# Between two layers: last product handed over by tiles, own queries from masked weights

## What was changed

- The last product of block 1 goes, tile by tile, alternately into two banks, and VectorE adds and measures each tile as it comes. The normalised tiles of block 1 are announced one by one.
- The transposes of block 0's normalised rows stand ahead of that product instead of behind it.
- Own queries: GpSimd multiplies the query weights with the four factors (early, at layer 0), and TensorE sums four products over all 1,024 turned tokens. The 8 products that picked own normalised rows, ScalarE's copy of them, the two transposes back and VectorE's add of the bias at step 9 are gone; GpSimd sums own normalised rows and adds the bias.
- The query split stands ahead of both convolutions; the first convolution stands behind the last key split, the second ahead of the ring's first turn (item 8). GpSimd's two clears (of `va[1]` and `qslot[1]`) stand behind its first and second split of peaks.

```diff
@@ VectorE
+            def last_rows(bank):
+                for j in range(BT):
+                    row = x_of[1](j)
+                    dve.wait_ge(S["m2_ready"], 2 + j)
+                    v.tensor_tensor(row, row, ps[:, 3 if j % 2 else bank, tile(j)], ALU.add).then_inc(S["m2_kept"], 1)
+                    dve.wait_ge(S["m2_kept"], 2 + j)
+                    link(v.bn_stats(st[:, 1, j, :], row))
+                    ins = v.bn_aggr(mv[:, 1, j, :], st[:, 1, j, :])
+                ins.then_inc(S["l_var"], 1)
...
             split_rest(0, 0, "k_hi_kept", ps[:, 1, :], k_parts, blk(0), "k_parts_kept")
+            split_rest(0, 1, "q_hi_kept", ps[:, 0, OWN:2 * OWN], q_parts, slice(0, OWN), "q_parts_kept")
+            split_rest(1, 0, "k_hi_kept", ps[:, 1, :], k_parts, blk(1), "k_parts_kept")
             convolve(0)
-            split_rest(0, 0, "q_hi_kept", ps[:, 0, OWN:2 * OWN], q_parts, slice(0, OWN), "q_parts_kept")
-            split_rest(1, 1, "k_hi_kept", ps[:, 1, :], k_parts, blk(1), "k_parts_kept")
-            convolve(1)
...
             for item in RING_START:
+                if item == ("turn", 0):
+                    convolve(1)
                 ring_work(*item)
@@ TensorE
-            def last(bank, src, weights, ready):
+            def last(bank, src, weights, ready, other=None):
                 for j in range(BT):
+                    if other and j >= 2:
+                        pe.wait_ge(S["m2_kept"], j)
                     for fc in range(FC):
-                        ins = mm(ps[:, bank, tile(j)], ...
+                        ins = mm(ps[:, other if other and j % 2 else bank, tile(j)], ...
-                ins.then_inc(S[ready], 1)
+                    if other or j == BT - 1:
+                        ins.then_inc(S[ready], 1)
...
+            def normed_turned(s):
+                for j in range(BT):
+                    pe.wait_ge(S["l_n"], s + 1 + (j if s else 0))
+                    ins = nc.tensor.transpose(ps[:, (0, 7)[s], tile(j)], stage[:, s, tile(j)], ident)
+                ins.then_inc(S["l_t_psum"], 1)
...
-                    pe.wait_ge(S["picked"], CHUNKS)
-                    for i in range(OT):
-                        for c in range(CHUNKS):
-                            n = OT * c + i
-                            ins = mm(ps[:, 0, tile(i)], stage[:, n // BT, tile(n % BT)], picked_ident[:, tile(c)],
-                                     start=c == 0, stop=c == CHUNKS - 1)
-                    ins.then_inc(S["own_psum"], 1)
-                    turn(7, lambda j: stage[:, 1, tile(j)]).then_inc(S["l_t_psum"], 1)
-                    pe.wait_ge(S["own_ready"], 1)
-                    mm(ps[:, 0, OWN:2 * OWN], wcol("q"), x3_own, start=True, stop=True).then_inc(S["lq_ready"], 1)
+                    pe.wait_ge(S["m2_kept"], 1 + BT)
+                    normed_turned(1)
+                    pe.wait_ge(S["picked"], 2 * CHUNKS)
                     pe.wait_ge(S["l_t_kept"], 2)
+                    for c in range(CHUNKS):
+                        ins = mm(ps[:, 0, OWN:2 * OWN], own_wq[:, tile(c)], x3_t[:, c * OWN:(c + 1) * OWN], start=c == 0,
+                                 stop=c == CHUNKS - 1)
+                    ins.then_inc(S["lq_ready"], 1)
                     pe.wait_ge(S["k_parts_kept"], 1)
                     mm(ps[:, 1, :], wcol("k"), x3_t[:, blk(1)], start=True, stop=True).then_inc(S["lk_ready"], 1)
...
-            for units in TAIL:
-                for u in units:
-                    unit(*u)
+            for u in [*TAIL[0], *TAIL[1]]:
+                unit(*u)
+            normed_turned(0)
+            for u in TAIL[2]:
+                unit(*u)
             keys_values(0)
             keys_values(1)
@@ GpSimd
             for n in range(ALL_G):
                 split(n)
                 if n == 0:
-                    own_rows()
+                    clear_values()
+                    pool.wait_ge(S["l_n"], 1 + BT)
+                    link(own_rows(xb_own, flat(stage)))
+                    pool.wait_ge(landed["rows"], 16 * NDMA["rows"])
+                    g.tensor_tensor(tiled(xb_own), tiled(xb_own), rep("bo", OT), ALU.add).then_inc(S["xb_ready"], 1)
+                if n == 1:
+                    clear_queries()
+                    pool.wait_ge(S["m2_kept"], 1 + BT)
+                    own_rows(x1_own, x_tok).then_inc(S["x1_own_ready"], 1)
```

More of the change, by code:

```diff
@@ L271, in build @@
         sel_k, sel_q = (a.bitcast(BF16) for a in (hid0[0][:, 0:PARTS * PAIRS * P // 2], hid0[1][:, 0:PARTS * PAIRS * P // 2]))
-        picked_ident = sb("picked_ident", [P, CHUNKS * P])[:, :]
+        own_wq = sb("own_wq", [P, CHUNKS * P])[:, :]
         picked_wq = rot[:, SEQ + BLK:2 * SEQ]
@@ L306, in build @@
             "m_var m_rs m_n m_t_psum m_t_kept m1_ready m1_done m2_ready m2_kept "
-            "l_var l_rs l_n l_t_psum l_t_kept own_ready lk_ready lq_ready lv_ready k_hi_kept q_hi_kept k_parts_kept own_psum slots_ready slots_kept picked own_t_psum "
+            "l_var l_rs l_n l_t_psum l_t_kept lk_ready lq_ready lv_ready k_hi_kept q_hi_kept k_parts_kept slots_ready slots_kept picked "
             "q_parts_kept lv_kept xb_ready conv_scaled conv_done bk_ready bq_ready "
@@ L462, in unit @@
                 elif kind == "m2":
[L464 to L467, removed]
                     if n == 0:
+                        dve.wait_ge(S["m2_ready"], 1)
+                        v.tensor_tensor(x_tok[:, blk(0)], x_tok[:, blk(0)], ps[:, bank, :], ALU.add).then_inc(S["m2_kept"], 1)
+                        dve.wait_ge(S["m2_kept"], 1)
+                        stats(0, x_of[0], "l_var")
                         layer1_norm(0)
+                    else:
+                        last_rows(bank)
+            def last_rows(bank):
[7 more added lines that the diff above has]
+                ins.then_inc(S["l_var"], 1)
             def layer1_norm(s):
@@ L475, in layer1_norm @@
                 else:
-                    first_norm(s, x_of[s], lambda j: stage[:, s, tile(j)], 5, "l_n")
+                    dve.wait_ge(S["sd_ready"], 5)
+                    link(v.reciprocal(rs[:, s, :], sd[:, s, :]))
+                    for j in range(BT):
+                        v.tensor_scalar(stage[:, s, tile(j)], x_of[s](j), mv[:, s, j, 0:1], rs[:, s, j:j + 1], ALU.subtract,
+                                        ALU.mult).then_inc(S["l_n"], 1)
             ones = one_col[:, 0:1].to_broadcast([P, BLK])
@@ L604, in _ @@
             split_rest(0, 0, "k_hi_kept", ps[:, 1, :], k_parts, blk(0), "k_parts_kept")
+            split_rest(0, 1, "q_hi_kept", ps[:, 0, OWN:2 * OWN], q_parts, slice(0, OWN), "q_parts_kept")
+            split_rest(1, 0, "k_hi_kept", ps[:, 1, :], k_parts, blk(1), "k_parts_kept")
             convolve(0)
-            split_rest(0, 0, "q_hi_kept", ps[:, 0, OWN:2 * OWN], q_parts, slice(0, OWN), "q_parts_kept")
-            split_rest(1, 1, "k_hi_kept", ps[:, 1, :], k_parts, blk(1), "k_parts_kept")
-            convolve(1)
-            def add_bias():
-                dve.wait_ge(S["own_t_psum"], 1)
-                v.tensor_tensor(tiled(xb_own), tiled(ps[:, 6, 0:OWN]), rep("bo", OT), ALU.add).then_inc(S["xb_ready"], 1)
             ring = Count()
@@ L715, in expert_bias @@
                 dve.wait_ge(S["acc_ready"], 1)
-            beside = {9: (add_bias,),
-                      36: (lambda: heads_out(0),), 45: (expert_norm,), 47: (expert_normed,), 49: (keep_out1,),
+            beside = {36: (lambda: heads_out(0),), 45: (expert_norm,), 47: (expert_normed,), 49: (keep_out1,),
                       51: (route_start,), 53: (route_probs, lambda: route_best(3, 4)),
@@ L797, in hidden @@
                 ins.then_inc(S[ready], 1)
-            def last(bank, src, weights, ready):
+            def last(bank, src, weights, ready, other=None):
                 for j in range(BT):
+                    if other and j >= 2:
+                        pe.wait_ge(S["m2_kept"], j)
                     for fc in range(FC):
-                        ins = mm(ps[:, bank, tile(j)], src[:, fc * BLK + j * P:fc * BLK + (j + 1) * P],
+                        ins = mm(ps[:, other if other and j % 2 else bank, tile(j)], src[:, fc * BLK + j * P:fc * BLK + (j + 1) * P],
                                  weights[:, fc * D:(fc + 1) * D], start=fc == 0, stop=fc == FC - 1)
-                ins.then_inc(S[ready], 1)
+                    if other or j == BT - 1:
+                        ins.then_inc(S[ready], 1)
             def unit(kind, n, k=0):
@@ L871, in unit @@
                     pe.wait_ge(S["m1_done"], FC * (n + 1))
-                    last(bank, mlp_h[n], w0[:, W0["m2"]:W0["m2"] + HID], "m2_ready")
+                    if n:
+                        pe.wait_ge(S["p_t_kept"], KT)
+                    last(bank, mlp_h[n], w0[:, W0["m2"]:W0["m2"] + HID], "m2_ready", 3 if n else None)
             pe.wait_ge(S["consts"], 2)
@@ L954, in _ @@
             weigh(KT - 1)
+            def normed_turned(s):
```

(36 more changed lines are left out.)

## What the kernel has to compute

```python
# layer 0
xn = _layernorm(x)
x = x + L0_attn(xn) + L0_ffn(xn)        # L0_attn ends with x2 + gelu(h @ mlp_W1 + mlp_b1) @ mlp_W2 + mlp_b2
# layer 1
xn = _layernorm(x)
q, k, v = (split_heads(xn @ W) for W in (Wq, Wk, Wv))     # L1_ffn: 16 heads of 8 channels
attn_out = softmax(q @ k.T / sqrt(8)) @ v @ Wo + bo
out1 = _layernorm(xn + attn_out) * ln1_g + ln1_b          # then a top-2 choice of 8 experts
xs = depthwise_conv3(xn); xs = xs + xs @ pe_w.T           # L1_attn: q, k, v from xs, again 16 heads
x = x + L1_attn(xn) + L1_ffn(xn)
```

## Baseline

| what | us |
|---|---|
| median of three runs (lowest, highest) | 320.39 (319.59, 320.87) |
| profiled execution, its own time | 322.56 |
| its span on the slowest core | 320.8 |
| TensorE, ScalarE, VectorE, GpSimd busy in the span | 295.2, 202.6, 195.7, 44.7 |
| four transposes of a tile block ahead of the picks (from 150.60 in the chain of waits) | 0.54 |
| first item of the ring on TensorE (L1076) starts at | 164.38 |
| its first reduction on VectorE (L628) starts at | 165.01 |
| first scores (L1098) start at | 182.98 |
| cast of 512 keys to bf16 on VectorE (at 161.40) | 0.43 |
| VectorE idle ahead of the copy of the turned peaks (L635, at 176.00) | 1.86 |

### Profiler output for the unedited kernel

One profiled execution on the slowest core, in us unless ns is written; L12 is line 12 of the kernel. 1 busy time (PEld: TensorE's weight loads), 2 busy tenths in 40 slices (PEclk: granted clock), 3 DMA queues, 4 the chain that ended last, 5 costly groups with the idle time before them and its releaser, 6 DMA issues.

```text
span 320.8 us, 4778 instructions; the slowest of 8 cores (316.9 to 320.8 us)
## 1 busy us (share of the span) xinstructions
PE 295.2 (92%) x1754; PEld 168.2 (52%) x1768; DVE 195.7 (61%) x358; ACT 202.6 (63%) x374; POOL 44.7 (14%) x83
## 2 busy tenths in 40 slices
PE   7999989978999998998979899999999899989993
PEld 3455444526445565786634345443444444459993
DVE  4868694996806302343897485788888993514214
ACT  2568975894346438324477765667768799984433
POOL 0191030000003204201422610101100101000000
PEclk9998899999999999998899999999999999999889
DMA  6987403000000200044000081110100000000000
GB/s 140 337 240 17 113 0 98 0 2 0 0 0 6 94 0 1 2 137 127 0 0 0 1 258 41 20 13 2 22 4 2 2 1 3 0 2 1 2 0 16
DMA packets 11367, 13.67 MB, mean 43 GB/s; under 512 B 5192, under 2 KB 8272, under 8 KB 10960
## 3 DMA queue, kind: packets, MB, share of 16 engines
q1 hardware_dynamic: 11344, 13.37, 16.6%
HBM read 12.86 MB, written 0.46 MB: 42 GB/s over the span
## 4 chain that ended last, share of the span: by engine, by line
PE 58%; DVE 20%; ACT 13%; issue 4%; POOL 3%; DMA 1%; ACTq 0%; DVEq 0%; POOLq 0%
PE ps L796 9%; PE ps L1076 7%; PE ps L1098 6%; PE ps L1112 6%; ACT qk L1478 5%; PE ps L1181 5%; PE ps L1231 5%; PE ps L803 4%; DVE neg_m L628 3%; PE ps L1002 3%; PE ps L868 2%; PE ps L910 2%; DVE big L498 2%; DVE big L511 2%; PE ps L932 2%
## 5 line engine op out<-in xcount | busy, mean ns | idle before, releaser
L628 DVE TENSOR_REDUCE neg_m<-ps 128x1 f32<-128x1024 f32 x64 | 75.8, 1220 | 18.1 <-PE ps L1076 17.8
L1478 ACT ACTIVATE qk<-ps 128x512 f32<-128x512 f32 (+1 forms) x128 | 73.0, 600 | 17.6 <-PE ps L1098 17.0
L796 PE MATMUL ps<-we,wf 128*128 128x512 f32 x128 | 59.6, 612 | 1.2 <-ACT we L1280 1.2
L796 PEld LDWEIGHTS ps<-we,wf 128*128 128x128 f32 x128 | 24.0, 196 | 27.9 <-issue 27.0
L1098 PE MATMUL ps<-qslot,kslot 128*128 128x256 bf16 x128 | 24.4, 275 | 1.3 <-issue 1.3
L1098 PE MATMUL ps<-qk,kslot 128*128 128x256 bf16 x128 | 23.0, 275 | 0.4
L1513 ACT ACTIVATE qk<-ps,cols 128x256 f32<-128x256 f32 x32 | 12.9, 472 | 14.2 <-PE ps L1181 14.2
L1098 PEld LDWEIGHTS ps<-qslot,kslot 128*128 128x128 bf16 x128 | 10.2, 97 | 20.4 <-ACT qk L1478 8.4
L1112 PE MATMUL ps<-qk,wf 128*32 128x256 f32 x256 | 20.5, 391 | 0.0
L1076 PE MATMUL ps<-kslot,qk 128*128 128x512 bf16 x58 | 17.8, 380 | 1.7 <-DVE neg_m L628 1.1
L1076 PE MATMUL ps<-kslot,qslot 128*128 128x512 bf16 x57 | 17.4, 380 | 1.4 <-ACT kslot L1426 0.9
(11 more groups left out here) (244 smaller groups left out, 482.0 us busy)
## 6 DMA issues: line engine op xcount, KB each, us to landing
we<-in_L_ffn_We SPq DMA_DIRECT2D x2, 1024.0 KB, 7.6
wf<-in_wf SPq DMA_DIRECT2D x1, 1280.0 KB, 17.0
rot<-in_rot SPq DMA_DIRECT2D x1, 1024.0 KB, 12.6
wf<-in_wf SPq DMA_DIRECT2D x1, 1024.0 KB, 15.3
w<-in_w SPq DMA_DIRECT2D x1, 960.0 KB, 10.1
we<-in_sel_k SPq DMA_DIRECT2D x1, 768.0 KB, 5.4
we<-in_sel_q SPq DMA_DIRECT2D x1, 768.0 KB, 5.4
w<-in_w SPq DMA_DIRECT2D x1, 580.0 KB, 19.2
```

The source lines that it names most:

```text
L628: v.tensor_reduce(neg_m[:, g % 2, at:at + 1], pair, AX.X, ALU.max, negate=True).then_inc(S["ring_free"], 1)
L796: ins = mm(ps[:, bank, :], wf[:, at:at + P], src[:, blk(fc)], start=fc == 0, stop=fc == FC - 1)
L1478: fn(probs_of(a, step, par * 2 * OWN, 2 * OWN), ps[:, score_bank(n), :], ACT.Exp, scale=HEAD_SCALE[a]).then_inc(S["probs_done"], 1)
```

## Timing with the edit

Faster: a run takes 0.84% less time than it did.

The changed kernel took 317.66 us (317.51 to 317.83), against 320.4 us before: a ratio of 0.9916, 95% interval 0.9894 to 0.9938, or 2.7 us less.

The account below looks back on a forecast made before the run. It took one dependence chain, from block 1's last product through keys, splits and slots to the first peak, as the bound, no busy engine. 1.0 us lost against 1.8, 0.6 and 0.2 gained nets 1.6: 318.8 us, range 317.6 to 320.3.

Parts of the forecast that it names:

- 1.0 us lost: Before block 1's last product: waiting for block 0's rows and their transposes (0.54) start the product about 1.0 us later.
- 1.8, 0.6 and 0.2 gained: Keys end 7.0 us behind the product, not 8.8; key split starts 0.6 earlier; two dropped transposes give 0.2.
- The cast beside the clear: VectorE's query cast of 1.20 us beside GpSimd's clear should fall below 0.43, letting the key split start 0.6 us earlier.
- The shorter tail of the last product: Behind block 1's last product only the last tile's add and statistics (whole: 0.69 and 0.87) stay, some 1.2 us less.
- The masked query product: Replaces the pick of 2.40 us with as many columns, 1,024; costs 1.8 to 2.4 us, must await block 1's turned copy.
- The second convolution: At the ring's first turn: it fits the 1.86 us for which VectorE idled there.
- slower case: About 322 us, chance 0.06: TensorE's clock stays low through query and key products; second convolution and GpSimd's sums delay first turns.
- A shift of the first peak: Behind the first peak TensorE is nearly full, so a shift of that peak should pass on to the end.
- two transposes dropped from the score steps: Two transposes no longer done in the steps: 0.2 us gained.
- The clock: Longer wait ahead of the last product might keep TensorE's granted clock, 0.83 there, low through query and key products.

## Afterwards

### Why the prediction came close, and which of its steps failed

The prediction was 318.8 us with a range of 317.6 to 320.3; 317.66 was measured, at the range's lower edge. The sum came out near because errors on both sides offset each other. Its terms were 1.0 us lost and 1.8, 0.6 and 0.2 gained, 1.6 in all. On a core whose clock did not fall the same four terms measured 1.0 lost and 1.6, 1.2 and 0.3 gained; two terms of 1.1 us that the sum had at nothing, one a gain and one a loss, cancelled. That makes 2.1 us. That these two were equally large is luck.

**Main cause of the outcome.** The gain comes from when GpSimd works, not from the new hand-over. Two moves of GpSimd's work, put into the old kernel without anything else of the change (the four early picks out of the start, the two clears out of the stretch between the layers), gave 317.42 us, a ratio of 0.9908 (0.9884 to 0.9931), against 0.9916 for the whole change. On a core whose clock did not fall the picks alone gave 1.1 us at the end, the clears alone 1.3, both together 2.4 and the whole change 2.1.

**The early picks were left out of the sum.** The prediction counted nothing ahead of layer 0's last product. The old kernel spent 2.36 us of GpSimd at 15 us on four products with the identity, from which own rows were picked later, and the change drops them; behind them came two clears and then the norms that ScalarE waited for, 2.02 us of idle time, 0.96 with the change. All engines reach the end of the MLP 1.1 us earlier. With these four products alone moved to a later place, the median core gained 1.1 us.

**The cast beside the clear was named rightly and sized at half.** The prediction gave the stall of the query cast (fp32 to bf16 on VectorE, beside a clear on GpSimd) 0.6 us. With the clears alone moved, the first peak and the end came 1.3 us earlier. At full clock the cast took 1.69 us against 0.29, and everything on VectorE, the first convolution, the query split and the key split, stood in one queue that ended later than the key product. The 0.6 was read from a core at 0.81 of full clock: there the cast began 1.05 us ahead of the clear's end, at full clock 1.54, and the key split began 1.3 us behind the key product's end, at full clock 2.0 (0.7 with the change). The Trainium skill, page "SBUF — State Buffer", section "Who interferes with whom", says that GpSimd and VectorE's casts, copies and `tensor_scalar` operations in a two-port mode lock the same pair of ports, for the whole instruction. The traces agree: the cast ended 0.15 us behind the clear's end, and a `tensor_scalar` put beside a clear took 3.22 us instead of 0.48.

**The shorter tail of the last product held, and its price too.** Predicted: the product starts 1.0 us later, and 1.2 us of add and statistics leave the path. Measured: from the start of the MLP's last first-layer product to the product 2.5 us instead of 1.5; from the product's end to the last aggregate's end 0.9 us instead of the 2.1 that it takes with the block handed over whole. With the block handed over whole again and all else as changed, a core whose clock did not fall lost 1.3 us.

**The masked query product came as priced**: 1.97 us, predicted 1.8 to 2.4. Keys ended 6.5 us behind the last product, predicted 7.0; the old 8.8 was 8.1 at full clock, so this gain was 1.6 and not 1.8.

**The second convolution did not fit into the idle time at the first turn.** It fits VectorE's idle time, but that idle time was GpSimd's time for splitting the peaks, which TensorE needs for the first turn (the transpose of the split peaks). The split took 2.49 us beside the convolution and 1.27 without, TensorE waited 0.98 us for it, and 1.1 us were lost between the first peak and the first turn. The prediction named such a hold-up only as a condition of its slower case, at a chance of 0.06, and not in its sum. With the convolution put behind the turn the split was back at 1.27 us, but the convolution then met a clear and the kernel took 321.09 us. The same section of the Trainium skill says that a VectorE instruction with two SBUF inputs contends with GpSimd instructions that read SBUF, and not with those that only write it. The traces agree: an operation of the convolution with two inputs kept its 0.75 us beside a clear, and beside two such operations a subtraction of the split took 0.72 us instead of 0.21 and a cast 0.71 instead of 0.19, each ending 0.05 to 0.07 us behind the operation beside it.

**A shift of the first peak passed on to the end only in part.** 2.9 us at the first peak became 1.8 at the first scores, by that collision, and 2.1 at the end. In the runs without that collision it passed on whole: 1.3 us at the first peak gave 1.3 at the end with the clears alone moved. The last 0.3 us stand where the prediction had 0.2 for two transposes dropped from the score steps; no run separates them.

**The clock was weighed the wrong way.** The prediction's slower case began with the longer wait ahead of the product keeping the clock low. TensorE waited 1.40 us there, and all eight cores of the profile kept full clock behind it. The clock instead gave part of the gain: 46 of 80 core records of the old kernel (one core in one execution each) show a mean clock under 0.996, none of 32 of the changed one. In the old kernel TensorE was granted half clock for some 3.4 us behind a gap of 2.4 us near 45 us, on three cores of a profile's eight, at 0.4 us to the end; with 1.8 us, after the picks were gone, on none. Dearer is a fall at the first peaks, behind waits of 0.66, 0.97 and 0.87 us for the late splits and slots: with the picks alone moved three cores of eight had it and ended some 1.7 us later than the others, and of the old kernel's two profiles one core of eight had it in the first, none in the second. With the clears moved, alone, with the picks or in the whole change, these waits are 0.50 to 0.55 and 0.87 us, and none of 24 cores fell there. Of the 2.7 us, 2.1 are gained on a core whose clock did not fall; I attribute the other 0.6 to such falls on the slowest of eight cores, which is argued from the records and not separated by a run.

**Open.** Hand-over by tiles and masked weights bring the first peak 0.6 us earlier than the two moves alone; a place for the second convolution that keeps that gain, away from both the split and the clear, was not tried. The first convolution's new place had no run of its own: with the two moves alone and with the whole change the key split begins 0.7 us behind the key product's end, and the first peak 3.7 us behind the key split's start, so no gain of it shows there.

### What to carry to other kernels

When two engines share ports, idle time on one is free only if the other is not on the path at that moment: before work is moved into a gap, ask which engine everybody is waiting for in it, and whether the moved work slows that one. Work at the start of a little-used engine can hold up all others through one small result far behind it in the queue, so follow its order and not its share of the span. With eight cores the time is that of the unluckiest: compare cores that ran undisturbed to see a mechanism, and count how many cores fell to see the time.

### What the runs showed of the hardware that was not expected

Whether half clock follows a gap is decided core by core within one execution: behind the same 2.4 us gap three cores of eight fell to 0.50 and five did not (four and four with the clears moved), and a fall cost the products behind it up to 1.7 us (5.37 against 3.67), of which 0.4 us reached the end. With the last block handed over whole, half clock came behind gaps of 1.43 and 0.78 us in a row on seven of eight cores; with tiles, 0.19 and 0.78, on none. So 1.2 us more of waiting cost 1.3 us at the end where the clock held, and 2.8 to 4.1 us where it fell (on six cores; the seventh was already 0.3 us late ahead of the gap).
